# A prologue whose step order is listed one by one, with a second set of quantisation buffers

**Profiler page.** The page is one execution under the profiler, slowest core; times in us unless marked ns, Lnnn a source line. Parts: engine busy times, 40 slices in busy tenths (PEclk is TensorE's granted clock), DMA queues, the critical chain, the costliest instruction groups (busy, mean ns, idle before and its releaser), DMA issues.

```text
span 2588.2 us, 45294 instructions
## 1 busy us (share of the span) xinstructions
PE 2305.7 (89%) x15688; PEld 1236.5 (48%) x15688; DVE 1457.3 (56%) x2962; ACT 1041.2 (40%) x1961; POOL 663.0 (26%) x619
## 2 busy tenths in 40 slices
PE   4667698998899999999899999999899998998899
PEld 3333355555444455555444445555444445555444
DVE  6563677777611277777721257777731236666631
ACT  2222266566400156656500145665520135556520
POOL 2555233233400023423410022342420001111130
PEclk8778799999899999999999999999999999999999
DMA  8423322322534022232524113223433202122511
GB/s 304 138 102 132 133 72 72 105 75 68 218 117 163 1 65 73 74 104 70 216 98 152 44 27 102 73 74 105 152 141 115 91 19 65 48 54 64 176 53 49
DMA packets 120347, 259.19 MB, mean 100 GB/s; under 512 B 16156, under 2 KB 67380, under 8 KB 119092
## 3 DMA queue, kind: packets, MB, share of 16 engines
q1 hardware_dynamic: 118068, 255.92, 30.1%
q10 hardware_dynamic: 2048, 0.27, 0.1%
HBM read 148.91 MB, written 56.62 MB: 79 GB/s over the span
## 4 chain that ended last, share of the span: by engine, by line
PE 69%; ACT 9%; DVE 7%; issue 7%; DMA 3%; POOL 3%; ACTq 1%; SPq 0%; DVEq 0%; POOLq 0%
PE work L653 25%; PE proj L653 23%; PE work L819 4%; PE pv L776 4%; ACT scores L958 4%; PE scores L754 3%; PE scores L756 3%; ACT p_region L957 3%; PE work L677 2%; PE pv L779 2%; DMA stack_region<-max_rows 2%; DVE scalars L1173 1%; PE scores L760 1%; DVE wo_region L1036 1%; POOL wo_region L1323 1%
## 5 line engine op out<-in xcount | busy, mean ns | idle before, releaser
L653 PE MATMUL proj<-xs_region,wqk_region 128*128 128x512 f16 x3072 | 735.3, 380 | 16.5 <-DVE wo_region L1059 9.0
L1237 DVE TENSOR_TENSOR p_region<-scores,p_region 128x512 f16<-128x512 f32 x576 | 393.5, 687 | 236.4 <-ACT scores L958 233.1
L957 ACT ACTIVATE p_region<-scores,scalars 128x512 f16<-128x512 f32 x576 | 403.8, 701 | 135.0 <-PE scores L760 89.5
L653 PEld LDWEIGHTS proj<-xs_region,wqk_region 128*128 128x128 f16 x3072 | 287.9, 98 | 334.0 <-DVE wo_region L1059 13.7
L1066 DVE TENSOR_REDUCE max_parts<-work 128x1 f32<-128x512 f32 (+3 forms) x768 | 397.6, 548 | 25.3 <-PE work L677 15.7
L958 ACT ACTIVATE scores<-scores,scalars 128x512 f32<-128x512 f32 x576 | 389.5, 676 | 0.0
L653 PE MATMUL work<-ot_region,xs_region 128*128 128x512 f16 x1536 | 353.4, 390 | 14.3 <-DVE wo_region L1188 4.8
L891 ACT ACTIVATE qk_stage<-wo_region 128x512 f16<-128x512 f32 x128 | 80.3, 627 | 684.7 <-DVE wo_region L1059 661.0
L1339 POOL TENSOR_TENSOR qk_stage<-wo_region,qk_stage 128x512 f16<-128x512 f32 x128 | 147.7, 1154 | 794.6 <-ACT qk_stage L891 794.6
L653 PE MATMUL work<-wo_region,ot_region 128*128 128x512 f16 x1536 | 340.0, 383 | 5.0 <-DVE ot_region L1268 3.8
L776 PE MATMUL pv<-v_region,p_region 128*128 128x129 f16 x2304 | 235.0, 220 | 59.8 <-DVE p_region L1237 47.7
(11 more groups left out here) (116 smaller groups left out, 2438.3 us busy)
## 6 DMA issues: line engine op xcount, KB each, us to landing
wqk_region<-w_split SPq DMA_DIRECT2D x64, 512.0 KB, 5.1
stack_region<-qk_stage SPq DMA_DIRECT2D x256, 128.0 KB, 2.4
wo_region<-in_L_attn_x_dram SPq DMA_DIRECT2D x32, 512.0 KB, 5.7
stack_region<-qk_stage SPq DMA_DIRECT2D x256, 64.0 KB, 2.0
wo_region<-w_split SPq DMA_DIRECT2D x4, 4096.0 KB, 13.1
x_split<-wo_region SPq DMA_DIRECT2D x24, 512.0 KB, 2.7
xs_region<-in_L_attn_x_dram SPq DMA_DIRECT2D x24, 512.0 KB, 11.7
xs_region<-x_split SPq DMA_DIRECT2D x24, 512.0 KB, 4.4
```

Source lines behind the costliest of these rows:

```text
L653: ins = pe.matmul(bank[:, :], stationary(a, k), moving(b, k), start=(k == 0 and i == 0), stop=(k == n - 1 and i == 2))
L957: act.activation(P[:, c, 0, :], ST[n % 3][:, :], ACT.Exp, scale=s_("e_s"))
L1237: v.tensor_tensor(P[:, c, 1, :], ST[n % 3][:, :], P[:, c, 0, :], ALU.subtract).then_inc(st_free, 1)
```

**Starting point.**

| | us |
|---|---|
| median of 3 runs | 2593.67 |
| lowest and highest | 2592.58, 2597.53 |
| the profiled execution's own time | 2589.95 |
| span of its profile | 2588.2 |
| TensorE (PE) busy | 2305.7 (89%) |
| VectorE (DVE) busy | 1457.3 (56%) |
| ScalarE (ACT) busy | 1041.2 (40%) |
| GpSimd (POOL) busy | 663.0 (26%) |
| mean granted TensorE clock | 0.969 of full speed |

**Computes.**

```python
xn = (x - mean) / sqrt(var + 1e-5)                   # over the last axis
q, k, v = split(xn @ W_qkv.T + b_qkv, 3)             # 16 heads of 64
scores = where(causal, -inf, q @ k.T * 64 ** -0.5)
attn = softmax(scores) @ v                           # heads put together again
ffn = (xn * scale).astype(fp8) / scale @ ((input2 * scale1).astype(fp8) / scale1)
out = x + (attn @ W_out.T + b_out) + ffn
```

**Change tried.** The list of prologue steps is no longer generated by loops but written out word by word; each word takes the next step of its kind. The loops gave each x tile one round (v, xb, xn, xf, xy, v, qy) with weight steps shared out between them, and the last matrix after all tiles. The steps that were one for all engines are cut by engine: `xy` into `xa` (ScalarE, and the next load), `xd` (VectorE) and `xp` (GpSimd); `qy` and `qs` into `za`, `zd`, `zp` and the store `zs`, each with a place of its own in the list. The second FFN input is quantised in its own buffers (`zy`, `zm`) with its own semaphores; `zy` lies over the two `qk32` buffers, so the last segment of each prologue projection waits for all eight tiles to be quantised. Mean, variance and reciprocal deviation have a column per x slot. The load of the first weight pair is a step (`lw`), two projections can come before the last x tiles, and `v` waits for the half of the weight matrix that it reads. The same arithmetic is done, and the same number of steps; the batches keep their order.

```diff
+FIRST_ORDER = """
+    m m m m m m xs m xn bq m xs m w xn w xp xd w w m xa m xf xf w m w w w za w w w zd m w w m xa zp
+    xs m m w w xf zs zd za xf w xn v zp xd m xp zs v za m xf m xb xs w xn zd zp xa v w xf xd v zs w
+    m xf xb w m za xp zd w xs w xf w w m xd m m xa m zs v xn v w w w za w m xb zd zp w w xf xp xa zp
+    xp xs xf zs xb xd zp zd v m za v w w w w xs v w w w xn za zp zs xa zd w w v w xf xd xp xf xb w
+    za w zd m v xn v zp zs lw xf xf xb xa w xd xs v w xp m proj m w w proj proj proj m xn w proj
+    proj m xf proj w xf xa m xb m proj xd v proj m proj proj m w w proj v w w proj max proj max w xp
+    w w proj w proj max max max w w w w zs max max xb max w w w w v max max max
+""".split()
...
-    out = [("bq",)] + wm(2, 0, 3) + [("xs", 0), ("wm", 2, 3), ("xn", 0)] + xf(0) + wm(2, 4) + [("wa", 2), ("xs", 1)]
-    wv = wt(2)
-    out += wv[:4] + [("xy", 0)] + wv[4:]
-    weights = wm(1) + [("wa", 1)] + wt(1) + wm(0) + [("wa", 0)] + wt(0)
-    late = wm(3) + [("wa", 3)] + wt(3)
...
-    for t in range(NT):
-        some = []
-        for _ in range(3):
-            some.append(weights[:share])
-            weights = weights[share:]
-        if t >= turns:
-            some = [projection(2 * (t - turns)), [], projection(2 * (t - turns) + 1)]
-        out += [("v", t, 0)] + some[0] + [("xb", t)]
-        if t + 1 < NT:
-            out += [("xn", t + 1)] + xf(t + 1) + [("xy", t + 1)]
-        out += some[1] + [("v", t, 1)] + ([("qs", t - 1)] if t else []) + [("qy", t)] + some[2]
-        if t + 2 < NT:
-            out += [("xs", t + 2)]
...
+    rows = {
+        "bq": [("bq",)],
+        "m": [step for m in MATRICES for step in [("wm", m, i) for i in range(NT)] + [("wa", m)]],
+        "w": [("wt", m, i, g) for m in MATRICES for i in range(NT) for g in range(2)],
+        "xf": [("xf", t, g) for t in range(NT) for g in range(2)],
+        "v": [("v", t, half) for t in range(NT) for half in range(2)],
+        "lw": [("lw",)],
+        "proj": [step for n in range(4) for step in projection(n)],
+        "max": [("max", 2, u) for u in range(NU)] + [("mt", 2, 0), ("mr", 2, 0)],
+    }
+    for word in ("xs", "xn", "xa", "xd", "xp", "xb", "za", "zd", "zp", "zs"):
+        rows[word] = [(word, t) for t in range(NT)]
+    return [rows[word].pop(0) for word in FIRST_ORDER]
...
+        zy = wo_r[:, 7168:8192]
+        zm = stage[:, :, :, :].rearrange("p a l q -> p (a l q)").bitcast(fp32)
...
-                    if step[1:] == (0, 0):
-                        pe.wait_ge(work_free, 3 + pro_unit(("wt", 2, NT - 1, 1)) + 1)
+                    pe.wait_ge(work_free, 3 + pro_unit(("wt", 2, 4 * step[2] + 3, 1)) + 1)
...
-                    if seg == 0 and PROJ_UNITS[n][1] == 1:
-                        pe.wait_ge(work_free, 3 + pro_unit(("xf", NT - 1, 1)) + 1)
+                    if seg == 0:
+                        pe.wait_ge(work_free, 3 + pro_unit(("xf", 4 * PROJ_UNITS[n][1] + 3, 1)) + 1)
...
-                elif kind == "qy":
+                elif kind == "za":
                     act.wait_ge(w2_dma, 16 * (step[1] + 1))
-                    act.wait_ge(q_done, QUANTISED.index(step))
-                    act.activation(qy, w2t, ACT.Copy, scale=s_("scale1")).then_inc(q_y, 1)
+                    if step[1]:
+                        act.wait_ge(z_done, step[1])
+                    act.activation(zy, w2t, ACT.Copy, scale=s_("scale1")).then_inc(z_y, 1)
...
-                me.step(v.bn_aggr(s_("mv", 2), stats))
-                v.tensor_scalar(s_("var"), s_("mv", 2)[:, 1:2], 1e-5, None, ALU.add).then_inc(var_ready, 1)
+                mv = s_("mv", 4)[:, 2 * slot:2 * slot + 2]
+                me.step(v.bn_aggr(mv, stats))
+                v.tensor_scalar(s_("var", 2)[:, slot:slot + 1], mv[:, 1:2], 1e-5, None, ALU.add).then_inc(var_ready, 1)
...
+                elif kind == "zp":
+                    g.wait_ge(z_m, step[1] + 1)
+                    rounded(zy, zm)
                     if step[1]:
 
                         g.wait_ge(w2_st, 16 * step[1])
-                    quantised(w2b)
+                    g.tensor_tensor(w2b, zy, zm, ALU.add).then_inc(z_done, 1)
```

More of the change, by code:

```diff
@@ L116 @@
 MATRICES = (2, 1, 0, 3)
-def first_steps():
[L121 to L128, removed]
-    out = [("bq",)] + wm(2, 0, 3) + [("xs", 0), ("wm", 2, 3), ("xn", 0)] + xf(0) + wm(2, 4) + [("wa", 2), ("xs", 1)]
-    wv = wt(2)
-    out += wv[:4] + [("xy", 0)] + wv[4:]
-    weights = wm(1) + [("wa", 1)] + wt(1) + wm(0) + [("wa", 0)] + wt(0)
-    late = wm(3) + [("wa", 3)] + wt(3)
-    turns = NT - 2
-    share = -(-len(weights) // (3 * turns))
-    mx = [("max", 2, u) for u in range(NU)] + [("mt", 2, 0)]
-    for t in range(NT):
-        some = []
-        for _ in range(3):
-            some.append(weights[:share])
-            weights = weights[share:]
-        if t >= turns:
-            some = [projection(2 * (t - turns)), [], projection(2 * (t - turns) + 1)]
-        out += [("v", t, 0)] + some[0] + [("xb", t)]
-        if t + 1 < NT:
-            out += [("xn", t + 1)] + xf(t + 1) + [("xy", t + 1)]
-        out += some[1] + [("v", t, 1)] + ([("qs", t - 1)] if t else []) + [("qy", t)] + some[2]
-        if t + 2 < NT:
-            out += [("xs", t + 2)]
[L151 to L158, removed]
@@ L181, in pro_unit @@
     return units(PRO[:PRO.index(step)])
-QUANTISED = [s for s in PRO if s[0] in ("xy", "qy")]
 SPLIT = [(m, i) for m in MATRICES[1:] for i in range(NT)]
@@ L376, in block_kernel @@
         q_y, q_m, q_done = sem("q_y"), sem("q_m"), sem("q_done")
+        z_y, z_m, z_done = sem("z_y"), sem("z_m"), sem("z_done")
         held = sem("held")
@@ L496, in _ @@
                             load_raw(3, i)
-                elif kind == "xy" and step[1] + 2 < NT:
+                elif kind == "xa" and step[1] + 2 < NT:
                     t = step[1]
                     sp.wait_ge(work_full, pro_unit(("xf", t, 1)) + 1)
-                    sp.wait_ge(q_y, QUANTISED.index(step) + 1)
+                    sp.wait_ge(q_y, t + 1)
                     load_x(t + 2, t % 2)
@@ L504, in _ @@
                     sp.dma_start(xq_d[step[1], :, :], xqs).then_inc(xq_st, 16)
-                elif kind == "qy" and step[1] + 1 < NT:
-                    sp.wait_ge(q_y, QUANTISED.index(step) + 1)
+                elif kind == "za" and step[1] + 1 < NT:
+                    sp.wait_ge(z_y, step[1] + 1)
                     load_w2_rows(step[1] + 1)
-                elif kind == "qs":
-                    sp.wait_ge(q_done, QUANTISED.index(("qy", step[1])) + 1)
+                elif kind == "zs":
+                    sp.wait_ge(z_done, step[1] + 1)
                     sp.dma_start(w2_d[:, :, step[1], :].rearrange("c p n -> p c n"),
                                  w2b.rearrange("p (c n) -> p c n", c=2)).then_inc(w2_st, 16)
-                elif kind == "proj" and step[2] == 0 and step[1] == 0:
+                elif kind == "lw":
                     for slot in range(2):
@@ L516, in _ @@
                         sp.wait_ge(w_st[slot], 16 * n)
+                        if slot == 0:
+                            sp.wait_ge(work_full, pro_unit(("wt", 1, NT - 1, 1)) + 1)
                         load_pair(slot, slot)
@@ L713, in _ @@
                 elif kind == "xb":
-                    x_quantised(bank, QUANTISED.index(("xy", step[1])))
+                    x_quantised(bank, step[1])
                 elif kind == "v":
                     pe.wait_ge(work_free, 3 + pro_unit(("xf", step[1], 1)) + 1)
-                    if step[1:] == (0, 0):
-                        pe.wait_ge(work_free, 3 + pro_unit(("wt", 2, NT - 1, 1)) + 1)
+                    pe.wait_ge(work_free, 3 + pro_unit(("wt", 2, 4 * step[2] + 3, 1)) + 1)
                     values(step[1], step[2], bank)
@@ L800, in pair @@
                             pe.wait_ge(work_free, free)
-                            x_quantised(bank, len(QUANTISED) + b * NT + p)
+                            x_quantised(bank, NT + b * NT + p)
                         elif kind == "ot":
@@ L903, in _ @@
                 bank = WK[u % 3]
-                if kind == "xy":
-                    x_scaled(step[1], step[1] % 2, QUANTISED.index(step))
-                elif kind == "qy":
+                if kind == "xa":
+                    x_scaled(step[1], step[1] % 2, step[1])
+                elif kind == "za":
                     act.wait_ge(w2_dma, 16 * (step[1] + 1))
-                    act.wait_ge(q_done, QUANTISED.index(step))
-                    act.activation(qy, w2t, ACT.Copy, scale=s_("scale1")).then_inc(q_y, 1)
+                    if step[1]:
+                        act.wait_ge(z_done, step[1])
+                    act.activation(zy, w2t, ACT.Copy, scale=s_("scale1")).then_inc(z_y, 1)
                 elif kind == "xf":
@@ L925, in _ @@
                 elif kind == "proj" and step[2] == SEGS - 1:
+                    act.wait_ge(z_done, NT)
                     proj(step[1], 0)
@@ L973, in pair @@
```

(67 more changed lines are left out.)

**Outcome.** The kernel now needs 2.1% less time.

| | before | after |
|---|---|---|
| median, us | 2593.12 | 2539.18 |
| lowest and highest, us | 2590.49, 2597.53 | 2537.78, 2539.33 |
| the profiled execution's own time, us | 2589.95 | 2537.78 |
| span of its profile, us | 2588.2 | 2535.9 |
| first projection of the first pair starts at, us | 308.50 | 255.30 |

The ratio of after to before is 0.9786 (95% interval 0.9774 to 0.9798): 54 us less. The fifth and sixth rows say where: in the two profiled executions the prologue is 53.2 us shorter, and all that follows took 0.9 us more.

The account below looks back on a forecast made before the run. It took the order of steps, with no engine full, to bound the 308 us prologue. Gains of 26, 20 and 8 us, less about 2, made 52 us: 2542 us, 8 times in 10 between 2512 and 2572.

Parts of the forecast that it names:

- 46 us less idle time: PE's free time in the prologue: 26 us of 66 won in the middle stretch, 20 us of 22 in the last.
- 8 us from a higher clock: Prologue matmuls: some 8 us won at a higher clock than the 0.82 granted, as PE stands still less.
- 2 us taken off: Prologue projections and stores must now wait for all of the second input: about 2 us lost.
- The ring of the shared pair: Prologue: the shared buffers chain four engines; ScalarE may refill only after DVE hands over and POOL works about 8.5 us.
- Some 20 us of TensorE's idle time: Last 38 us of the prologue: moving the last matrix's steps under V products wins nearly all of PE's 22 free us.
- the 36.3 us that TensorE waited for normalised tiles: Prologue: PE's wait for normalised tiles, given as 36 us and read as a sign that step order bounds the time.
- the 26 us for the middle stretch: Middle stretch of the prologue: two fifths of PE's 66 us free time expected to be won.
- engines run ahead of each other: Prologue: the change lets engines run ahead of each other while removing no work; no size of its own.
- The risk that was named: Prologue: a step too early on one engine holds all behind; the 36 us wait doubles, some 2615 us; slower 0.07.
- The floor that was named: New prologue, put at some 256 us: cannot go below DVE's 180 and PE's 191 busy us.

**Why the prediction was right.**

**The size and the place.** Forecast were 2542 us and a gain made in the prologue alone; measured were 2539.2 us, with the prologue 53.2 us shorter (308.5 to 255.3 us) and everything behind it 0.9 us longer. TensorE's idle time in the prologue fell by 39.6 us and its busy time by 13.6. The forecast of 52 us was made of 46 us less idle time, 8 us from a higher clock and 2 us taken off, so the sum came out by two errors that offset each other: 44 us of idle time against 39.6, and 8 us of busy time against 13.6.

Below, "old loops" is the step order of the kernel before and "new list" that of the changed kernel; "separate buffers" are the second pair for the second FFN input; the last weight matrix stands "at the end" or, with its steps among those of the x tiles, "forward".

**The main cause** of the 54 us is that the new succession of steps lets TensorE's products run on while the quantisations and the weight steps go on beside them, and it can do so only with two pairs of buffers. Neither part does it alone: separate buffers in the old loops won 10 us; the new list with the shared pair won 9; both together won 55, all by the ratios to the kernel before. The surplus of the two is 36 us (32 by the lengths of the prologue in the profiles), the largest piece of the gain. It does not hang on the last matrix: with that matrix left at the end, separate buffers won 10 us, the new list with the shared pair lost 11, and both together won 32. With the shared pair in the new list, ScalarE stood 79 us waiting for GpSimd to let go of it, and the chain of waits went through nine quantisations on GpSimd; in the kernel before it went through five, in the changed one through one.

**The ring of the shared pair.** The prediction read it from the chain of waits (GpSimd 8.5 us, four engines in turn) and took it for what bounds the prologue. It was half right. With separate buffers in the old loops, four of five quantisations left the chain, some 34 us of GpSimd's time, and yet only 10 us were won: a second chain of nearly the same length came to light, of scaling, rounding constants, V product, ScalarE's high part, VectorE's low part and next product. What the chain of waits shows is the longest path, not what is left when it is gone.

**The last matrix.** Some 20 us of TensorE's idle time were expected back from taking its steps out of the last 38 us; with the new list, putting them back there cost 23 us, and TensorE's idle time grew by 17. But the reason given, that TensorE and VectorE have free time in the middle, was not enough. In the old loops the same move made the kernel 9 us slower with the shared pair, and 14 us slower with separate buffers: with the shared pair the middle grew by 26.4 us, more than the 22 us of VectorE work that was moved. VectorE had idle time there, but the moved steps came onto the chain: with the matrix forward and separate buffers, five maxima in a row (5.6 us) stand on it between one tile's rounding constants and the next low part. In the new list the same move won 20 us with the shared pair and 23 with separate ones. That it has room because it spreads such steps one or two at a time behind products that already run is read from the list, and no run shows it by itself.

**The normalisation ahead of its use.** The prediction named the 36.3 us that TensorE waited for normalised tiles, and gave them no term besides the 26 us for the middle stretch. That wait is zero after the change. Separate buffers alone left it at 36.3 us, so it is the list that removes it; with each normalisation put back directly ahead of its use, 23.8 us of it came back, and the kernel was 10 us slower. A wait that goes is worth only the part that nothing else fills, here less than half.

**The clock.** 8 us were put down for matmuls at a higher granted clock; busy time fell by 13.6 us, at 0.91 instead of 0.82. This term was sized too low. The same 64 transposes of x took 421 ns each in the median before and 273 ns after. Over the runs the two go together only roughly: busy time up to the first pair was 188 us at 0.83 (new list, shared pair), 185 at 0.85 (new list, matrix at the end) and 178 at 0.91, but also 185.5 at 0.82 (old loops, matrix forward), 192.5 at 0.84 (new list, shared pair, matrix at the end) and 178 at 0.87 (normalisations late).

**Two waits that were not named.** TensorE's waits for the largest magnitude of a weight matrix fell from 32.0 to 17.7 us, and its wait of 7.3 us for the load of the first pair's weights went. With the last matrix put back at the end, the first kind grew again by 12.8 us. The load, which is a step of its own and comes earlier in the new list, was not put back alone.

**Engines running ahead through places of their own.** The prediction had engines run ahead of each other among the causes. As far as this comes from cutting each quantisation into a step per engine, it is worth nothing measurable: with the three steps put together again, the kernel took 2537.4 us, ratio 0.9783, against 0.9786. The order between kinds of steps matters, not the offset between engines within one. The risk that was named, a step placed too early that holds all behind it, did not come in the changed kernel, but it is real: the last matrix forward in the old loops lost 9 us. Its price of 2615 us was not what its own terms give, since 36 us more than 2593 is 2629.

**Projections waiting for the second input.** 2 us were deducted; the profile shows nothing of them. TensorE idled 0.7 us in all before the products of the four projections of the changed prologue.

**What was left out** is 12.2 us of VectorE busy time that came from the overlap itself (see below). It did not upset the sum, as VectorE was not full. The floor that was named, VectorE's 180 and TensorE's 191 busy us, moved with it: they became 192 and 178, with the prologue at 255.

**What was luck.** The 26 us for the middle are two fifths of TensorE's free time there, and nothing that was read from the profile gave that share. The rule behind it, that free time of the engines is room, would have promised a gain from moving the last matrix in the old loops, where it lost 9 us. The place of the gain and its direction were reasoned; the hit within 3 us was not.

Still open: of the 44 us that the list wins on top of separate buffers, 23 are the matrix and 10 the normalisations; the remaining 11 (finer mixing, the earlier load of the first pair's weights, V products that wait for half of their weight matrix only, two projections before the last x tiles) were not taken apart.

**What to carry to other kernels.**

Where all engines walk one list, idle time of an engine was room here only where the list put the work beside a running piece of the chain; put between two links of a chain, steps can cost their full length, here 26 us for 22 us of VectorE's work. An order in which work runs further ahead and a second buffer are one change: each gave 9 or 10 us alone, and 55 together, so neither should be given up on its own measurement. Start work for a product (here the normalisation) some steps ahead of it, but price a wait that goes at less than its length.

**What the runs showed of the hardware.**

Some VectorE instructions whose inputs all lie in SBUF were held up by GpSimd. Timeline of VectorE and of GpSimd in the changed kernel:

```profile
137.28 2.62 DVE L1000 TENSOR_SCALAR qk_stage<-wo_region 128x1024 uint32<-128x1024 uint32 x1 [4.87 <-ACT wo_region L898]
139.94 1.41 DVE L1001 TENSOR_SCALAR qk_stage<-qk_stage 128x1024 f32<-128x1024 f32 x1
...
142.24 0.15 DVE L1121 TENSOR_SCALAR scalars<-scalars 128x1 f32<-128x1 f32 x1
...
144.18 2.22 DVE L1134 TENSOR_SCALAR biases<-biases,scalars 128x8 f32<-128x8 f32 x1
```

```profile
137.01 2.34 POOL L1320 TENSOR_TENSOR wo_region<-wo_region 128x1024 f32<-128x1024 f32 x1
139.55 1.26 POOL L1323 TENSOR_SCALAR wo_region<-wo_region 128x1024 f32<-128x1024 f32 x1 [0.19 <-POOL wo_region L1320]
140.89 2.66 POOL L1330 TENSOR_TENSOR wo_region<-wo_region 128x1024 bf16<-128x1024 f32 x1
```

L1000 takes 0.69 us undisturbed. It started 0.27 us into a GpSimd operation and ended at 139.90, 0.55 us after that one's end (137.01 + 2.34 = 139.35): it was held until GpSimd was through. L1134, on 128x8 elements, took 2.22 us instead of 0.23; in the kernel before, one of its three took 2.41 us, beside a GpSimd operation too. L1121, on 128x1 elements, ran in 0.15 us in the middle of a GpSimd operation and was not held. The rounding constants took 0.69 us each before and on average 0.95 to 1.22 after, 11.6 us more over the 32 of them. The other side is seen too: GpSimd's last operation of a quantisation took 2.35 us before, 2.47 and 2.51 on average after. One of the two instructions that write the constants before, and both after, for the tiles of x:

```profile
L1013 DVE TENSOR_SCALAR wo_region<-wo_region 128x1024 f32<-128x1024 f32 x16 | 11.1, 694 | 0.5
```

```profile
L1001 DVE TENSOR_SCALAR wo_region<-wo_region 128x1024 f32<-128x1024 f32 x8 | 9.7, 1215 | 0.3
L1000 DVE TENSOR_SCALAR wo_region<-wo_region 128x1024 uint32<-128x1024 uint32 x8 | 8.8, 1096 | 1.5 <-ACT wo_region L856 1.5
```

Instructions that read PSUM (the low parts at 745 ns) and the reductions (1208 to 1211 ns) kept their time. The Trainium skill bears on this in "SBUF — State Buffer", section "Who interferes with whom": VectorE and GpSimd share one pair of ports, held exclusively for a whole instruction, by VectorE in its two-port modes or with two inputs in SBUF, and never by a reduction. The trace agrees on the holding and on the reductions; it does not name an instruction's mode. The price of the overlap here is 12.2 us on 180.
